# A gated cross-attention and expert kernel on one core: TensorE's attention step put in order of the part of the array that each matmul uses

**Profile.** One profiled execution on the slowest core, in us unless ns is written; L12 is line 12 of the kernel. 1 busy time (PEld: TensorE's weight loads), 2 busy tenths in 40 slices (PEclk: granted clock), 3 DMA queues, 4 the chain that ended last, 5 costly groups with the idle time before them and its releaser, 6 DMA issues.

```text
span 677.4 us, 16666 instructions
## 1 busy us (share of the span) xinstructions
PE 639.2 (94%) x5135; PEld 431.1 (64%) x5138; DVE 522.9 (77%) x1456; ACT 378.2 (56%) x692; POOL 354.0 (52%) x539
## 2 busy tenths in 40 slices
PE   8989999999999999999999989899999999999980
PEld 3445555555555555555555458788898888888870
DVE  3577888888888888888888647677767778787874
ACT  2367777776767777767676633333334544545430
POOL 5132545454645555666655555882042565665653
PEclk9999999999999999999999989999999999999996
DMA  3223344444444443444432477644776999999987
GB/s 106 71 67 118 115 136 147 142 148 144 149 146 149 143 150 130 153 140 141 138 133 91 165 255 278 221 149 148 227 239 202 300 356 349 339 360 336 320 279 276
DMA packets 65043, 129.56 MB, mean 191 GB/s; under 512 B 8640, under 2 KB 12736, under 8 KB 64704
## 3 DMA queue, kind: packets, MB, share of 16 engines
q1 hardware_dynamic: 45072, 78.40, 34.1%
q0 software_dynamic: 10368, 33.56, 14.8%
q10 hardware_dynamic: 9520, 16.54, 7.6%
HBM read 74.20 MB, written 54.26 MB: 190 GB/s over the span
## 4 chain that ended last, share of the span: by engine, by line
PE 80%; DVE 9%; DMA 4%; issue 2%; POOL 1%; SPq 1%; ACT 1%; DVEq 0%; POOLq 0%; ACTq 0%
PE s_ps L1300 14%; PE bank_a L1279 9%; PE st_ps L1323 8%; DVE nmax L1004 7%; PE st_ps L1427 4%; PE st_ps L1428 4%; PE st_ps L1429 4%; PE bank_c L1240 4%; PE s_ps L1408 4%; PE st_ps L1331 3%; DMA expert_out<-y_sb 3%; PE bank_b L1288 3%; PE bank_q L1381 2%; PE bank_a L1440 2%; PE bank_a L1439 2%
## 5 line engine op out<-in xcount | busy, mean ns | idle before, releaser
L1004 DVE TENSOR_REDUCE nmax<-s_ps 128x8 f32<-128x1024 f32 x128 | 156.5, 1223 | 58.6 <-PE s_ps L1300 57.1
L763 ACT ACTIVATE probs<-st_ps 128x1024 f32<-128x1024 f32 x128 | 131.1, 1024 | 63.2 <-PE st_ps L1331 59.5
L1300 PE MATMUL s_ps<-k_t,q_t 32*128 32x256 f32 x1024 | 144.9, 399 | 10.5 <-DVE nmax L1004 9.9
L1323 PE MATMUL st_ps<-q_t,k_t 32*128 32x512 f32 x512 | 144.3, 639 | 0.3
L1300 PEld LDWEIGHTS s_ps<-k_t,q_t 32*128 32x128 f32 x1024 | 89.7, 184 | 59.3 <-DVE nmax L1004 32.4
L704 POOL DMA_INDIRECT y<-expert_out,rows_all x64 | 64.4, 1006 | 55.3 <-DMA expert_out<-y_sb 37.2
L1427 PE MATMUL st_ps<-w_hi,zh 128*128 x284 | 85.9, 302 | 1.8 <-DVE zl L1103 1.8
L1428 PE MATMUL st_ps<-w_lo,zh 128*128 x284 | 79.8, 281 | 0.0
L1429 PE MATMUL st_ps<-w_hi,zl 128*128 x284 | 79.7, 281 | 0.0
L842 ACT ACTIVATE t_sb<-u_sb 128x256 f32<-128x256 f32 x71 | 29.7, 418 | 77.2 <-DVE u_sb L1113 77.2
L665 POOL DMA_INDIRECT slots<-z,slot_i x64 | 64.5, 1008 | 15.8 <-issue 15.4
(11 more groups left out here) (185 smaller groups left out, 1399.1 us busy)
## 6 DMA issues: line engine op xcount, KB each, us to landing
expert_out<-y_sb SPq DMA_DIRECT2D x71, 256.0 KB, 4.2
z_s<-slots ACTq DMA_DIRECT2D x63, 256.0 KB, 4.4
x_in<-in_x SPq DMA_DIRECT2D x32, 256.0 KB, 2.7
wst<-in_w SPq DMA_DIRECT2D x32, 256.0 KB, 2.6
x_res<-in_x SPq DMA_DIRECT2D x32, 256.0 KB, 2.7
x_scratch<-x_res SPq DMA_DIRECT2D x32, 256.0 KB, 2.0
r_in<-x_scratch SPq DMA_DIRECT2D x32, 256.0 KB, 5.5
out<-r_in SPq DMA_DIRECT2D x32, 256.0 KB, 5.1
```

Of the source, the lines that this page charges most:

```text
L763: a.activation(out, st_ps[:, :].rearrange("t (k n) -> t k n", k=2), ACT.Exp, scale=HD ** -0.5).then_inc(exp_done[half], 1)
L1004: v.tensor_reduce(out, s_ps[:, :].rearrange("s (r g c t) -> s r g c t", r=2, g=2, c=2), X_AXIS, ALU.max, negate=True).then_inc(max_done, 1)
L1300: last = t_.matmul(s_ps[:, HALF * rr + 2 * P * gg:HALF * rr + 2 * P * (gg + 1)], q_t[r2][row:row + ROWS32, P * g_:P * (g_ + 1)], k_t[r2][r ...
L1323: t_.matmul(st_ps[:, HALF * rr:HALF * (rr + 1)], k_t[r][row:row + ROWS32, P * i:P * (i + 1)], q_t[r][row:row + ROWS32, :], start=True, sto ...
```

**Starting point.**

| what | value |
|---|---|
| time, median of 3 runs | 680.97 us (680.59 to 681.47) |
| profiled execution's span | 677.4 us |
| TensorE matmul busy, whole span | 639.2 us (94%) |
| VectorE busy, whole span | 522.9 us (77%) |
| ScalarE busy, whole span | 378.2 us (56%) |
| GpSimd busy, whole span | 354.0 us (52%) |
| maxima (L1004), x128 | 156.5 us busy, 1223 ns each |
| idle time ahead of the maxima | 58.6 us, 57.1 of it ended by the score matmuls |
| score matmuls (L1300), x1024 | 144.9 us busy, 10.5 us idle ahead of them, 9.9 ended by the maxima |
| chain that ended last | PE 80%, DVE 9%, DMA 4%, issue 2% |

**Reference program.**

```python
x = x + tanh(g_xattn) * attention(layernorm(x), ctx, ctx)   # 32 query heads, 8 key heads, 16 wide
x = x + tanh(g_ffn) * experts(layernorm(x))                 # 8 experts of 256, 2 chosen per row

def experts(x):
    logits = tanh(x @ Wg1.T) @ Wg2.T
    _, top_idx = top_k(logits, 2)
    scores = softmax of the two top logits, at their experts
    h = silu(einsum('td,ehd->teh', x, Wup) + bup)
    down = einsum('teh,eoh->teo', h, Wdown) + bdown
    return einsum('te,teo->to', scores, down)
```

**Patch.** The pieces of the step are put in another order, and on TensorE those that use the array in the same way stand together. Before, the list was scores 0, first gate matmul, transposes of the maxima, scores 1, rank counts, second gate matmul, weighted sum 0, scores 2, rows back 0, weighted sum 1, key and query transposes, scores 3, gate rows, rows back 1. After, it is scores 0 with the second gate matmul; rows back 1, transposes of the maxima, gate rows; scores 1; weighted sum 0 with the first gate matmul; scores 2; rank counts, rows back 0, key and query transposes; scores 3; weighted sum 1. The second gate matmul and the rank counts write `bank_a` in place of `bank_c` and `bank_b`. VectorE, ScalarE and GpSimd get lists to match: the finished rows, the gate rows and the second gate matmul move one step later, the choice of experts moves to the step of the slots, and nearly all of it stands between `maxima(1)` and `maxima(2)`. No matmul and no other operation is added or left out. The code after the last step, shown in part, finishes the pieces that now come later.

```diff
@@ -658,6 +651,16 @@
                     g.tensor_tensor(ve_o[:, :], mv_o[:, 1:2], eps[:, :], ALU.add).then_inc(o_ve, 1)
                     pool.wait_ge(o_ve, b5 + 1)
                     g.tensor_tensor(rs_o[:, :], ve_o[:, :], minus_half[:, :], ALU.pow).then_inc(o_rs, 1)
+                if valid(b0):
+                    pool.wait_ge(n_mv, b0 + 1)
+                    wait(pool, n_done, b0)
+                    g.tensor_tensor(ve_n[:, :], mv_n[:, 1:2], eps[:, :], ALU.add).then_inc(n_ve, 1)
+                    pool.wait_ge(n_ve, b0 + 1)
+                    g.tensor_tensor(rs_n[:, :], ve_n[:, :], minus_half[:, :], ALU.pow).then_inc(n_rs, 1)
+                    pool.wait_ge(w_hi_done, b0 + 1)
+                    g.tensor_tensor(w_lo[:, bass.ds(b0 * WCHUNK, WCHUNK)], wst[:, :],
+                                    w_hi[:, bass.ds(b0 * WCHUNK, WCHUNK)].bitcast(F32),
+                                    ALU.subtract).then_inc(w_lo_done, 1)
                 if valid(b7):
                     pool.wait_ge(sloti_done, b7 + 1)
                     hold(0, b7)
@@ -665,12 +668,6 @@
                         g.indirect_dma_start(
                             out=slots_d, out_offset=bass.IndirectOffsetOnAxis(ap=slot_i[q7][:, j:j + 1], axis=0),
                             in_=z[q7][:, :], in_offset=None).then_inc(scattered[q7], 16)
-                if valid(b0):
-                    pool.wait_ge(n_mv, b0 + 1)
-                    wait(pool, n_done, b0)
-                    g.tensor_tensor(ve_n[:, :], mv_n[:, 1:2], eps[:, :], ALU.add).then_inc(n_ve, 1)
-                    pool.wait_ge(n_ve, b0 + 1)
-                    g.tensor_tensor(rs_n[:, :], ve_n[:, :], minus_half[:, :], ALU.pow).then_inc(n_rs, 1)
                 if s == SOLO:
                     pool.wait_ge(st_done[1], 2 * B)
...
@@ -771,21 +767,26 @@
 
                 if valid(b4):
                     exps(b4, 1, 0)
+                if valid(b6):
+                    gate_rows(b6)
                 if valid(b3):
                     act.wait_ge(nmt_done, b3 + 1)
                     wait(act, st_done[1], 2 * (b3 - 2) + 2)
                     a.activation(nm_t[p3_][:, :], bank_q[:, :].bitcast(BF16)[:, 0:D], ACT.Copy).then_inc(nmt_copied, 1)
-                if valid(b6):
-                    gate_tanh(b6)
-                if valid(b4):
-                    exps(b4, 1, 1)
-                    o_out(b4, 0)
                 if valid(b1):
                     act.wait_ge(c_loaded[p1_], ring2(b1, p1_))
                     wait(act, pv_done, 2 * (b1 - 3))
                     a.activation(v_aug[r1][:, :].rearrange("p (k c) -> p k c", c=32)[:, :, 0:HD],
                                  c_in[p1_][:, :].rearrange("p (k d) -> p k d", d=HD), ACT.Copy,
                                  scale=gates[:, 0:1]).then_inc(v_done, 1)
+                if valid(b4):
+                    exps(b4, 1, 1)
+                    o_out(b4, 0)
+                if valid(b6):
+                    gate_tanh(b6)
+                if valid(s):
+                    act.wait_ge(w_loaded, 16 * (s + 1))
+                    a.activation(w_hi[:, bass.ds(s * WCHUNK, WCHUNK)], wst[:, :], ACT.Copy).then_inc(w_hi_done, 1)
                 if valid(b3):
                     exps(b3, 0, 0)
                 if valid(b1):
@@ -796,15 +797,10 @@
                                      scale=parity[:, i:i + 1]).then_inc(kt_copied, 1)
                     act.wait_ge(qt_done, b1 + 1)
                     a.activation(q_t[r1][:, :], bank_q[:, :], ACT.Copy).then_inc(qt_copied, 1)
+                if valid(b3):
+                    exps(b3, 0, 1)
                 if valid(b4):
                     o_out(b4, 1)
-                if valid(b3):
-                    exps(b3, 0, 1)
-                if valid(b5):
-                    gate_rows(b5)
-                if valid(s):
-                    act.wait_ge(w_loaded, 16 * (s + 1))
-                    a.activation(w_hi[:, bass.ds(s * WCHUNK, WCHUNK)], wst[:, :], ACT.Copy).then_inc(w_hi_done, 1)
...
@@ -976,6 +974,12 @@
 
                 dve.wait_ge(idx_done, b + 1)
                 v.tensor_copy(idxf[:, :], idx8[:, 0:2]).then_inc(idxf_done, 1)
+
+            def finished_rows(b, q, p):
+
+                dve.wait_ge(o_rs, b + 1)
+                v.tensor_scalar(z[q][:, :], x_res[p][:, :], mv_o[:, 0:1], rs_o[:, :], ALU.subtract,
+                                ALU.mult).then_inc(z_done, 1)
 
             def masks(b, p):
...
@@ -1012,66 +1016,60 @@
                     v.tensor_copy(hi, src).then_inc(nm_hi, 1)
                     dve.wait_ge(nm_hi, b3 + 1)
                     v.tensor_tensor(lo, src, hi, ALU.subtract).then_inc(nm_lo, 1)
+                if valid(b6):
+                    finished_rows(b6, q6, p6_)
                 if valid(b2):
                     maxima(0)
+                if valid(b7):
+                    logits(b7, p7_, bank_a)
                 if valid(b5):
                     weights_sum(b5, 1)
                 if valid(b7):
-                    both_masks(b7, p7_)
+                    highest(b7, p7_)
                 if valid(b5):
                     attend(b5, q5, 1)
-                if valid(b2):
-                    maxima(1)
                 if valid(b1):
                     dve.wait_ge(n_rs, b1 + 1)
                     wait(dve, qt_done, b1)
                     v.tensor_scalar(q_perm[:, :].rearrange("s (g k d) -> s k g d", g=G, d=HD),
                                     x_in[p1_][:, :].rearrange("s (k g d) -> s k g d", g=G, d=HD),
                                     mv_n[:, 0:1], rs_n[:, :], ALU.subtract, ALU.mult).then_inc(n_done, 1)
+                if valid(b2):
+                    maxima(1)
+                if valid(b7):
+                    choices(b7, p7_)
                 if valid(b5):
                     dve.wait_ge(res_done, b5 + 1)
                     v.bn_stats(st_o[:, :], x_res[p5_][:, :]).then_inc(o_stats, 1)
+                if valid(b7):
+                    choices_out(b7)
                 if valid(b5):
                     dve.wait_ge(o_stats, b5 + 1)
+                    v.bn_aggr(mv_o[:, :], st_o[:, :]).then_inc(o_mv, 1)
                 if valid(b7):
-                    place(b7)
-                if valid(b5):
-                    v.bn_aggr(mv_o[:, :], st_o[:, :]).then_inc(o_mv, 1)
-                if valid(b6):
-                    logits(b6, p6_)
+                    masks(b7, p7_)
+                if valid(b0):
+                    dve.wait_ge(x_loaded[p0_], ring2(b0, p0_))
+                    v.bn_stats(st_n[:, :], x_in[p0_][:, :]).then_inc(n_stats, 1)
+                if valid(b7):
+                    both_masks(b7, p7_)
+                if valid(b0):
+                    dve.wait_ge(n_stats, b0 + 1)
+                    v.bn_aggr(mv_n[:, :], st_n[:, :]).then_inc(n_mv, 1)
                 if valid(b2):
                     maxima(2)
                 if valid(b7):
-                    slots(b7, p7_)
-                if valid(b6):
-                    dve.wait_ge(lg_copied, b6 + 1)
-                if valid(b5):
-                    dve.wait_ge(o_rs, b5 + 1)
-                    v.tensor_scalar(z[q5][:, :], x_res[p5_][:, :], mv_o[:, 0:1], rs_o[:, :], ALU.subtract,
-                                    ALU.mult).then_inc(z_done, 1)
-                if valid(b6):
-                    highest(b6, p6_)
+                    place(b7, bank_a)
                 if valid(b4):
                     weights_sum(b4, 0)
                 if valid(b7):
-                    slots_out(b7, q7)
+                    slots(b7, p7_)
                 if valid(b4):
                     attend(b4, q4, 0)
-                if valid(b6):
-                    choices(b6, p6_)
+                if valid(b7):
+                    slots_out(b7, q7)
                 if valid(b2):
                     maxima(3)
-                if valid(b0):
-                    dve.wait_ge(x_loaded[p0_], ring2(b0, p0_))
-                    v.bn_stats(st_n[:, :], x_in[p0_][:, :]).then_inc(n_stats, 1)
-                if valid(b0):
-                    dve.wait_ge(n_stats, b0 + 1)
-                if valid(b6):
-                    choices_out(b6)
-                if valid(b0):
-                    v.bn_aggr(mv_n[:, :], st_n[:, :]).then_inc(n_mv, 1)
-                if valid(b6):
-                    masks(b6, p6_)
 
             pipeline(step, SOLO, RING)
...
@@ -1241,17 +1241,24 @@
                                      start=(c == 0), stop=(c == DC - 1))
                 last.then_inc(lg1_done, 1)
 
-            def gate_second(b):
+            def gate_second(b, sums):
 
                 pe.wait_ge(th_done, b + 1)
-                t_.matmul(bank_c[:, 0:E], th_sb[:, :], wg2[:, :], start=True, stop=True).then_inc(lg2_done, 1)
-
-            def rank(b, p):
+                t_.matmul(sums[:, 0:E], th_sb[:, :], wg2[:, :], start=True, stop=True).then_inc(lg2_done, 1)
+
+            def rank(b, p, counts):
 
                 pe.wait_ge(m12_done, b + 1)
```

(133 more changed lines are left out.)

**Effect.** The kernel now needs 1.4% less time.

The changed kernel took 671.78 us (median of 4, 670.93 to 673.55) against 681.22 us for the kernel before; the ratio is 0.9862, 95% interval 0.983 to 0.9893. The forecast was 672 us with a range of 663 to 680.

The account below looks back on a forecast made before the run. TensorE was taken to bound the steady attention steps; 0.54 us saved less some 0.25 given back on VectorE makes a step about 11.2 us instead of 11.52, 8 us over some 28 steps. Forecast 672 us, range 663 to 680.

Parts of the forecast that it names:

- The main cause: TensorE in the steady attention steps: it sets the pace, and five of thirteen turns between strips, columns and whole array go.
- The sum for TensorE: TensorE's list in a step: a turn costs about 0.11 us on average, so five turns less give 0.54 us.
- the end of the step would not shrink: From scores(3) to scores(0): the path goes through maxima(3), not the matmuls filling the wait, so no gain there.
- What VectorE gives back: VectorE between maxima(1) and maxima(2): norm statistics and expert choice, 2.3 us in about 1.9, delay scores(3) by some 0.25 us.
- The feared case: VectorE's crowded stretch takes 3.0 us, maxima(2) starts 1 us late, step 12.0 us, kernel about 694 us; chance of slower 0.11.
- the 8 of the sum: Whole kernel: 0.3 us less a step over some 28 full steps gains 8 us, up to 15 if VectorE keeps up.

**Why the prediction was right in its time, and which of its steps were off.**

**The main cause holds: fewer turns of the array and one matmul hidden.** They took 0.65 us off TensorE's own work in a step, and the kernel went from 681.2 to 671.8 us. The forecast was that TensorE sets the pace, that a change of the part of the array in use (strips of rows, columns, the whole; a turn in what follows) costs time between matmuls, and that five of thirteen turns fall away. Tiny matmuls put among whole-array transposes show it directly: a step takes 11.56 us if they use strips and 11.19 if they use the whole array, 0.093 us for each of four turns. Five turns less are 0.46 us a step, if turns with columns cost the same. No run tried that; in the traces the first weighted sum takes 1.00 us from its start to the next in front of strips and 0.88 in front of columns, so 0.12 for one of them. The Trainium skill, on the page "TensorEngine Tiling (Array Packing)", section "Key Properties", says that a change of the tiling mode drains TensorE; the 0.093 us agree with that.

**The sum for TensorE was too small, in a term that it lacked.** It put a turn at about 0.11 us and the saving at 0.54 us a step. A turn is 0.093, but the step's own work on TensorE fell by 0.65 us (11.30 to 10.65, each the step less the wait for the maxima). The missing part is the second gate matmul: it stood by itself and now runs among the score matmuls, which use strips as it does. With it alone among the transposes again, the kernel took 687.5 us and a step 0.42 us more, of which two turns explain 0.19 and the matmul itself 0.24. 0.46 + 0.24 = 0.70 us, with the later start of the rank counts, 0.10 us, against it, gives 0.60 of the 0.65. One step read piece by piece, from start to start, agrees: the 0.31 us that the second gate matmul took are gone with one of the turns (the score matmuls that now hold it take 1.29 us as before), the rank counts come 0.10 later, and all other pieces together went from 5.84 to 5.41 us.

**That the end of the step would not shrink was right; it even grew.** The forecast was that from scores(3) to scores(0) the path goes through maxima(3) and not through TensorE's list. That stretch took 2.59 us before (215.36 to 217.95) and takes 2.76 now (208.31 to 211.07). TensorE's wait there rose from 0.22 to 0.44 us a step, and with two more turns and two tiny matmuls put into it the wait fell to 0.19 us, the step stayed at 11.09 us but for one of 11.54, and the kernel took 673.6 us.

**What VectorE gives back was about right in size and wrong in place.** The forecast was that VectorE gives back 0.25 us, from the crowded stretch between maxima(1) and maxima(2), with the operations there at 2.3 us. They take 2.0 us (204.97 to 206.98), and maxima(2) comes about 0.1 us late, with the rank counts. The greater part is elsewhere: the first slot product, behind maxima(2), takes 0.80 us in place of 0.16, because GpSimd subtracts at that time, and that costs 0.21 us a step: with the subtraction moved to either of two other places the product took 0.10 us and the time from maxima(2) to maxima(3) fell from 2.75 to 2.54 us. Together that is 0.31 us. No run turned the 0.21 into time: in both places the subtraction held another operation of VectorE, and the kernels took 704.9 and 685.5 us. The prediction put no price on where GpSimd's subtraction falls. The feared case, a crowded stretch of 3.0 us, maxima(2) 1 us late and 694 us, did not come.

**The step became 11.09 us, not 11.2, and a loss outside the steps paid for the difference; that the total came out so close is in part luck.** The forecast was 0.3 us less a step over 28 steps, and it counted nothing at the border of the two stages. Measured are 0.43 us a step, and 13.3 us in the first stage (tile 0 starts at 387.4 us in place of 400.7). But to the start of tile 8 it then takes 36.6 us in place of 31.6. Nearly all of these 5.0 us lie in three places of the trace:

- From tile 0's copy to the first matmul of its experts it is 4.03 us in place of 2.15. The choice of experts of one more block now stands on VectorE ahead of the first tile's rows, and its subtraction of one number per row lasts 1.73 us in place of 0.15, to the end of GpSimd's addition to the residual; TensorE waits 2.03 us for the masks behind it. All six other kernels with the new order have this too, with 1.42 to 1.75 us for that subtraction.
- Later TensorE waits 3.04 us in place of 1.51 for a tile behind a store of expert results.
- The next tile takes 5.01 us in place of 3.47. Behind that wait, which lasted to 418.2 us, the granted clock is 0.66 between 418 and 423 us, between the two levels of 1.2 and 2.4 GHz, where it had been 1.00. With two tiny whole-array matmuls added to each step that wait was 2.19 us, the clock stayed at 1.00 behind it, and the stretch took 34.0 us.

The six other kernels take 34.0 to 37.3 us for the same tiles. No run changed one of the three by itself, so what each is worth alone is not shown. So the 9.4 us measured against 9 forecast are 13 less some 4, and not the 8 of the sum. The profiled executions differ by 5.8 us only; a single late tile costs the changed one about 3 us near 595 us. No tile there is as late in the kernel before, nor in two of the others with the new order, so it need not belong to the change.

**What to carry to other kernels.**

Count the changes between strips, columns and the whole array in TensorE's list, and price one by equal work behind a different and behind an equal neighbour; a small matmul was cheapest here among large ones of the same kind, where it nearly vanished. Such savings count only where TensorE's list is the path: here, behind the last score group, in front of a wait for the reduction, two turns more were free. When the pace-setter's list gets shorter, place GpSimd's long operations by what VectorE does at the time, and look at what stands between two stages, where work that was moved later comes due.

**What the runs showed of the hardware that was not expected.**

- A turn of the array does not show in any duration. The tiny matmul has 0.17 us in either form; the cost is in the gaps between starts, 0.093 us each between strips and the whole array.
- VectorE operations of 0.1 to 0.3 us lasted until a GpSimd operation of 1.3 us was over: behind its subtraction a slot product (0.80 us), a subtraction (2.12 us) and a conversion with one input of two numbers (0.96 us), behind its addition to the residual a subtraction of one number per row (1.73 us). In the kernel before, the same GpSimd subtraction met a sum of masks (0.28 us, to its end at 209.4), and VectorE idled 0.58 us in front of the next maxima, so it cost nothing there. The maxima, which read PSUM, kept their 1.2 us in every run. The Trainium skill, "SBUF — State Buffer", section "Who interferes with whom", says that copies, casts and operations with two inputs in SBUF can contend with GpSimd and that the loser blocks fully, and that on this chip a tensor reduction never contends. The four stretched operations agree, and so do the maxima.
- The same section says that the order of issue decides who waits. The slot product fits: it starts 0.47 us after the subtraction. The 2.12 us operation does not, by its record: it starts 0.68 us before the subtraction and still ends 0.17 us after it. Nor does the 1.73 us one, which starts 0.43 us before the addition. Both started while GpSimd was issuing an indirect DMA. Whether such a start is only a dispatch stays open.
